# A decoder layer on 8 cores: the way of C, the gate and the first chunks into the scan loop is rebuilt

## The diff under test

C is no longer spread by sixteen broadcasting matmuls and four copies; it is transposed, copied by ScalarE, written to memory (16x128) and read back into all partitions by one DMA on SyncE's queue, ahead of `wout`. GpSimd's first product waits for that load. Softplus of chunk 1 runs right behind that of chunk 0, both du are turned before the first drive, each in a bank of its own, and `du` has four slots. Two gate projections stand before the drives, one behind the first three drives, and the last two in the loop at s = 1 and 2. Silu of the gate, before exp, a bound, ln, exp and a product, is one Silu operation for each half between two table loads, at s = 3. The load of `gw` moves from the end of the diagonals' preparation to s = 8. The second pair's products are halved as well, and the steps of later chunks' preparation and of the first keys move by one or two.

```diff
--- before.py
+++ after.py
@@ -36,12 +36,12 @@
 TILES = KC * BC
 DRING, SRING, PRING, QRING = 3, 4, 4, 4
 LAG, GATED_LAG, OUT_LAG, OUT_FIRST = 3, 2, 3, 20
-HALVED = range(2, DUOS - 3)
-GATED = 4
+HALVED = range(1, DUOS - 3)
+GATED, GATES = 4, 3
 WARM = 5
 LN_EPS, RMS_EPS = 1e-5, 1e-6
 NORM_SCALE = 2.0 ** 20
-EXP_MOST, EXP_TOP = 2.0 ** 120, 80.0
+EXP_TOP = 80.0
 LOG_EXP = "natural_log_exp_and_others"
 
 
@@ -50,7 +50,7 @@
 
 
 LATE_KEYS = [(BC - 1, "ctx"), (BC - 1, "mat")]
-READY_STEP, KEY_STEP = {0: 3, 1: 11}, {0: 5, 1: 19}
+READY_STEP, KEY_STEP = {0: 4, 1: 11}, {0: 5, 1: 19}
 KEY_PLAN = {
     "act": [("ready", 0, 0), ("pos", 0, 8), ("pos", 1, 8), ("pos", 2, 10), ("pos", 3, 10), ("ctx", 0, 13)],
     "dve": [("ready", 0, 2), ("key", 0, 3), ("key", 1, 3), ("key", 2, 5), ("key", 3, 5), ("mat", 0, 15), ("mat", 1, 15)],
@@ -58,8 +58,8 @@
     "pe": [("key", 0, 2), ("key", 1, 2), ("key", 2, 4), ("key", 3, 4), ("pos", 0, 7), ("pos", 1, 7), ("pos", 2, 9),
            ("pos", 3, 9), ("ctx", 0, 11), ("ctx", 1, 11), ("ctx", 2, 12), ("ctx", 3, 12), ("mat", 0, 14), ("mat", 1, 14)]}
 
-PREP = {"pe": {"dt": (-11, 0), "turn": (-6, 3)}, "act": {"soft": (-10, 1), "turn": (-6, 3)},
-        "dve": {"soft": (-10, 1), "du": (-8, 2), "low": (-5, 3)}}
+PREP = {"pe": {"dt": (-10, 1), "turn": (-6, 5)}, "act": {"soft": (-9, 2), "turn": (-6, 5)},
+        "dve": {"soft": (-9, 2), "du": (-8, 4), "low": (-5, 5)}}
 DT_PARTS = [(0, 1), (1, 1)] + [(2 * p, 2) for p in range(1, PAIRS)]
 DT_CHUNKS = [first for first, _ in DT_PARTS] + [DC]
 
@@ -147,11 +147,11 @@
         xt, xs, sg, y = lb("xt", [P, KC, P]), lb("xs", [P, DC, P]), lb("sg", [P, DC, P]), lb("y", [P, DC, P])
         dt = lb("dt", [P, DC, P])
         log1 = lb("log1", [P, 2, 2, P])
-        du = lb("du", [P, 2, P])
+        du = lb("du", [P, 4, P])
         du_t = lb("du_t", [P, 2, 2, BC, P], F32R)
         wx, wdt = lb("wx", [P, DC, 64]), lb("wdt", [P, DI])
         ssm_out, sq, rms = lb("ssm_out", [P, 64]), lb("sq", [P, 64]), lb("rms", [P, 3])
-        tsn, tst = lb("tsn", [P, RK]), lb("tst", [P, P])
+        tsn, tst, c_t = lb("tsn", [P, RK]), lb("tst", [P, P]), lb("c_t", [NS, P])
         b_nrm, c_nrm = lb("b_nrm", [P, NS]), lb("c_nrm", [P, NS])
         b_hi, b_lo = lb("b_hi", [P, BC, NS]), lb("b_lo", [P, BC, NS])
         ctx1 = [lb(f"ctx1{j}", [P, KC, 65]) for j in range(BC)]
@@ -236,6 +235,12 @@
             n = ATT.index(name)
             engine.wait_ge(att_free[n % 2], n // 2 + 1)
 
+        def turned(e):
+            return sum_ps[0] if e == 1 else prep_ps
+
+        def du_slot(e):
+            return 2 * (e % 2)
+
         def pair_slot(p):
             return p % 2
 
@@ -246,6 +251,7 @@
             held = drive_ps[2] if e == 1 else prep_ps
             return [held[:, c * P:(c + 1) * P] for c in range(DT_PARTS[e][1])]
 
+        c_rows = nc.dram_tensor("c_rows", (NS, P), F32, kind="Internal").ap()
         block = whole.enter_context(nc.Block())
 
         @block.sync
@@ -268,6 +274,8 @@
                     load("wo", wo_sb[64 * r:64 * r + 64, c, 64 * r:64 * r + 64], wo[64 * r:64 * r + 64, c, :])
             for j in range(BC):
                 load(f"ctx_t{j}", ctx1[j][:, :, 0:64], ctx_t[j])
+            sp.wait_ge(c_row, 16)
+            load("c_all", c_all[:, :, :], c_rows.partition_broadcast(P))
             load("wout", wout[:, :, :], w_out)
             load("x_res", x1[:, :], x_tok)
             load("us", us_sb[:, :], up_s)
@@ -343,9 +351,6 @@
                     pool.dma_start(dst[:, rows, :], src[:, rows, :]).then_inc(landed[name], 16)
 
 
-            need(pool, f"win{2 * PAIRS - 1}")
-            load_ffn("gw", gw, gate_w)
-
             def diagonals(h, b):
                 some = slice(h * GH, (h + 1) * GH)
                 for part, diag, ready in ((b_hi, diag_hi, b_hi_done), (b_lo, diag_lo, b_lo_done)):
@@ -364,8 +369,8 @@
                 q, b = u // BC, u % BC
                 h = q % NH
                 pool.wait_ge(scan_done, u + 1)
-                if u < NH * BC:
-                    pool.wait_ge(cbc_done, NG // NH * (h + 1))
+                if u == 0:
+                    need(pool, "c_all")
                 if q >= PRING:
                     pool.wait_ge(prod_used, q - PRING + 1)
                 pool.tensor_tensor(prod[:, q % PRING, :, b * L:(b + 1) * L], state[:, u % SRING, :, :],
@@ -396,7 +401,7 @@
                     if s % BC == 0 and s // BC - 1 in HALVED:
                         halve(s // BC - 1)
                 if s == 2 * NH * BC:
-
+                    load_ffn("gw", gw, gate_w)
                     pool.wait_ge(gate_full, 2)
                     pool.memset(wq_pad[:, :, :], 0.0).then_inc(pad_done, 1)
             pool.wait_ge(prod_used, DUOS)
@@ -468,6 +473,10 @@
             act.activation(rms[:, :], rms[:, :], ACT.Exp, scale=-0.5).then_inc(rms_root, 1)
             act.wait_ge(tst_full, 1)
             act.activation(tst[0:RK, :], prep_ps[0:RK, 0:P], ACT.Copy).then_inc(tst_done, 1)
+            act.wait_ge(c_t_full, 1)
+            act.activation(c_t[:, :], drive_ps[0][0:NS, 0:P], ACT.Copy).then_inc(c_t_done, 1)
+            act.wait_ge(c_t_done, 1)
+            act.dma_start(c_rows, c_t[:, :]).then_inc(c_row, 16)
 
             def softplus_log(e):
 
@@ -484,7 +493,7 @@
 
                     act.wait_ge(drive_full, NH * BC * (first - 2))
                 act.activation(du_t[:, pair_slot(first // 2), first % 2:first % 2 + n, :, :],
-                               prep_ps[:, 0:n * BC * P].rearrange("p (c b d) -> p c b d", c=n, b=BC),
+                               turned(e)[:, 0:n * BC * P].rearrange("p (c b d) -> p c b d", c=n, b=BC),
                                ACT.Copy).then_inc(du_t_hi, 1)
 
             def decays(s):
@@ -503,19 +512,14 @@
                         ACT.Exp, scale=neg_a[:, d, h * GH + n:h * GH + n + 1])
                 ins.then_inc(decay_done, 1)
 
-            def gate_exps(h):
-
-                act.wait_ge(gate_full, h + 1)
-                act.activation(sg[:, 4 * h:4 * h + 4, :], att_ps[h][:, :].rearrange("p (c t) -> p c t", c=4),
-                               ACT.Exp, scale=-1.0).then_inc(gate_exp, 1)
-
-            def gate_sigmoids(h):
-
-                part = sg[:, 4 * h:4 * h + 4, :]
-                act.wait_ge(gate_step, h + 1)
-                act.activation(part, part, ACT.Ln, bias=1.0).then_inc(gate_log, 1)
-                act.wait_ge(gate_log, h + 1)
-                act.activation(part, part, ACT.Exp, scale=-1.0).then_inc(gate_sig, 1)
+            def gates():
+
+                act.preload_act_table_set("silu_and_others")
+                for h in range(2):
+                    act.wait_ge(gate_full, h + 1)
+                    act.activation(sg[:, 4 * h:4 * h + 4, :], att_ps[h][:, :].rearrange("p (c t) -> p c t", c=4),
+                                   ACT.Silu).then_inc(gate_done, 1)
+                act.preload_act_table_set(LOG_EXP)
 
             def copy_ucat():
                 held, free = att_filled(act, "ucat")
@@ -542,15 +546,14 @@
                     act.activation(gt[0:65, :], held[0:65, :], ACT.Copy).then_inc(free, 1)
 
             softplus_log(0)
+            softplus_log(1)
             act.wait_ge(neg_step, 2)
             decays(0)
             du_by_token(0)
             decays(1)
-            softplus_log(1)
+            du_by_token(1)
             decays(2)
             decays(3)
-            du_by_token(1)
-            gate_exps(0)
             for s in range(UNITS):
                 if s + 2 * BC < UNITS:
                     decays(s + 2 * BC)
@@ -559,11 +562,8 @@
                         softplus_log(p)
                     if name == "turn":
                         du_by_token(p)
-                if s == 1:
-                    gate_sigmoids(0)
-                    gate_exps(1)
-                if s == 3:
-                    gate_sigmoids(1)
+                if s == GATES:
+                    gates()
                 if s == GATED + 1:
                     copy_ucat()
                 for name, j, c in key_work("act", s):
@@ -688,8 +688,8 @@
             dve.wait_ge(rms_root, 1)
             held = ssm_out
             dve.tensor_scalar(tsn[:, :], held[:, 0:RK], rms[:, 0:1], None, ALU.mult).then_inc(tsn_done, 1)
+            dve.tensor_scalar(c_nrm[:, :], held[:, RK + NS:64], rms[:, 2:3], None, ALU.mult).then_inc(c_done, 1)
             dve.tensor_scalar(b_nrm[:, :], held[:, RK:RK + NS], rms[:, 1:2], None, ALU.mult).then_inc(b_done, 1)
-            dve.tensor_scalar(c_nrm[:, :], held[:, RK + NS:64], rms[:, 2:3], None, ALU.mult).then_inc(c_done, 1)
             def dt_bounded(e):
 
                 first, n = DT_PARTS[e]
@@ -712,33 +712,18 @@
                                                    op0=ALU.add, op1=ALU.max)
                 ins.then_inc(dt_done, 1)
                 dve.wait_ge(dt_done, e + 1)
-                if e > 0:
-                    dve.wait_ge(du_t_full, e)
```

(87 more changed lines are left out.)

## What the kernel has to compute

```python
proj = hidden_states @ W_in.T                 # x: 64 steps per sequence, 1024 channels; gate: 1024
x, gate = proj[..., :D_IN], proj[..., D_IN:]
x = silu(conv4(x) + conv_b)
ts, Bm, Cm = split(x @ W_x.T, (32, 16, 16))   # each then divided by its root mean square
dt = softplus(ts @ W_dt.T + b_dt)
A = -exp(A_log)
def step(state, inp):                         # state: 1024 channels x 16
    dt_t, B_t, C_t, u_t = inp
    dA = exp(dt_t[..., None] * A)
    state = state * dA + (dt_t * u_t)[..., None] * B_t[:, None, :]
    return state, einsum('bdn,bn->bd', state, C_t)
y = (scan(step) + x * D) * silu(gate)
return y @ W_out.T
```

## Where the time went without the edit

| What | us |
|---|---|
| time, median of 3 runs (lowest to highest) | 175.88 (175.59 to 176.45) |
| the profiled execution's own time | 175.67 |
| its span on the core profiled | 174.1 |
| last diagonals of B on GpSimd: start, length | 33.35, 1.03 |
| scans of units 0, 1, 2, 3: start | 31.93, 34.45, 39.97, 42.88 |
| last scan: start | 102.00 |
| TensorE busy in the span | 144.0 (83%) |
| VectorE, ScalarE, GpSimd busy | 113.0, 91.8, 87.1 |

### One profiled run, no edit

How to read it: one execution, slowest core, us unless ns; L and a number is a source line. 1 busy time by engine, 2 the same in 40 slices (tenths; PEclk the granted TensorE clock), 3 DMA queues, 4 the chain that set the end, 5 groups by cost and what they waited for, 6 DMA issues and landing times.

```text
span 174.1 us, 3205 instructions; the slowest of 8 cores (172.6 to 174.1 us)
## 1 busy us (share of the span) xinstructions
PE 144.0 (83%) x865; PEld 112.5 (65%) x865; DVE 113.0 (65%) x218; ACT 91.8 (53%) x251; POOL 87.1 (50%) x95
## 2 busy tenths in 40 slices
PE   0099878895997499799999999895999887999960
PEld 0099767883886278556766888341678844889860
DVE  0007834868999989973999972459886552346462
ACT  0206555849899459974774610027757635144521
POOL 7914029942288799999799991213447000000000
PEclk9999999999699969999999999999699999999998
DMA  3799999999600100000000000299999900000001
GB/s 100 186 290 323 309 309 305 315 294 266 136 4 0 53 11 4 0 4 0 0 0 0 4 2 0 56 306 267 315 296 361 364 2 0 4 0 0 0 4 60
DMA packets 6897, 21.54 MB, mean 124 GB/s; under 512 B 3264, under 2 KB 3776, under 8 KB 5984
## 3 DMA queue, kind: packets, MB, share of 16 engines
q0 software_dynamic: 864, 11.01, 20.4%
q1 hardware_dynamic: 5296, 10.23, 20.4%
q10 hardware_dynamic: 720, 0.09, 0.3%
HBM read 21.07 MB, written 0.26 MB: 123 GB/s over the span
## 4 chain that ended last, share of the span: by engine, by line
PE 63%; DVE 13%; issue 8%; ACT 7%; DMA 4%; POOL 2%; DVEq 1%; SPq 0%; ACTq 0%; POOLq 0%
PE bank L1069 9%; PE bank L1286 7%; PE bank L1044 6%; DMA win<-in_w_in 4%; PE bank L983 4%; PE bank L1078 4%; PE bank L1136 4%; PE bank L1240 4%; DVE state L749 3%; PE bank L1226 3%; PE bank L1218 3%; PE bank L1309 2%; PE bank L1268 2%; PE bank L1024 2%; PE bank L1100 2%
## 5 line engine op out<-in xcount | busy, mean ns | idle before, releaser
L371 POOL TENSOR_TENSOR prod<-state,c_all 128x512 f32<-128x512 f32 x31 | 40.4, 1317 | 11.4 <-DVE state L749 11.4
L500 ACT ACTIVATE decay<-dt,neg_a 128x126 f32<-128x126 f32 x128 | 39.3, 391 | 7.4 <-DVE state L749 6.8
L749 DVE TENSOR_TENSOR_SCAN state<-decay,bank 128x512 f32<-128x512 f32 x32 | 37.9, 1207 | 2.7 <-PE bank L1044 2.4
L1069 PEld LDWEIGHTS bank<-prod,ident 128*128 128x128 f32 x168 | 21.0, 196 | 1.8 <-issue 1.5
L1069 PE MATMUL bank<-prod,ident 128*128 128x128 f32 x168 | 22.0, 279 | 0.0
L1044 PE MATMUL bank<-diag_hi,du_t 128*128 128x512 f32 x32 | 17.1, 533 | 4.5 <-DVE state L749 3.0
L983 PE MATMUL bank<-xt,win 128*128 128x128 f32 x64 | 9.6, 316 | 9.0 <-DMA win<-in_w_in 9.0
L670 DVE SCALAR_TENSOR_TENSOR xs<-bank,cw,xs 128x126 f32<-128x126 f32 (+2 forms) x24 | 6.8, 340 | 14.6 <-ACT xs L443 14.1
L378 POOL TENSOR_TENSOR prod<-prod 128x512 f32<-128x512 f32 x11 | 14.3, 1299 | 1.6
L983 PEld LDWEIGHTS bank<-xt,win 128*128 128x128 f32 x64 | 9.1, 230 | 9.0 <-issue 9.0
L1044 PE MATMUL bank<-diag_lo,du_t 128*128 128x512 f32 x32 | 13.1, 408 | 0.0
(11 more groups left out here) (167 smaller groups left out, 305.1 us busy)
## 6 DMA issues: line engine op xcount, KB each, us to landing
win<-in_w_in SPq DMA_DIRECT2D x8, 512.0 KB, 11.0
gw<-in_gate_w POOLq DMA_DIRECT2D x2, 1792.0 KB, 19.8
uw<-in_up_w POOLq DMA_DIRECT2D x2, 1792.0 KB, 14.4
dw<-in_down_w POOLq DMA_DIRECT2D x2, 1792.0 KB, 20.6
wout<-in_w_out SPq DMA_DIRECT2D x1, 2048.0 KB, 17.5
gs_bc<-in_gate_s SPq DMA_DIRECT2D x1, 896.0 KB, 15.4
c<-in_ctx SPq DMA_DIRECT2D x4, 128.0 KB, 5.1
xt<-in_x_t SPq DMA_DIRECT2D x1, 256.0 KB, 3.7
```

What stands on the lines that cost most here:

```text
L371: pool.tensor_tensor(prod[:, q % PRING, :, b * L:(b + 1) * L], state[:, u % SRING, :, :], c_all[:, h * GH:(h + 1) * GH, b * L:(b + 1) * L] ...
L500: ins = act.activation(decay[:, q % DRING, :, n, 1:L], dt[:, d, :].rearrange("p (b l) -> p b l", b=BC)[:, :, 1:L], ACT.Exp, scale=neg_a[:, ...
L749: dve.tensor_tensor_scan(state[:, u % SRING, :, :].rearrange("p n l -> p (n l)"), decay[:, q % DRING, b, :, :].rearrange("p n l -> p (n l) ...
L1069: mm = pe.matmul(to, ident[:, :], prod[:, q % PRING, n, :], start=False, stop=(h == NH - 1 and n == left - 1))
```

## Forecast, written ahead of the run

Hand-overs were taken to bound the kernel up to about 60 us, TensorE afterwards. 3 us of idle time, 1.95 of broadcasts and about 0.9 of halving, less about 0.4, made 5.5: 175.9 to 170.4 us, range 167.0 to 174.3.

## Measured

Run time went down by 0.5%.

The kernel takes 175.34 us after the change (median of 16 runs, 173.94 to 176.17) and 176.27 us before it, measured beside it. The ratio is 0.995 with a 95% interval of 0.9929 to 0.997: faster by about 0.9 us, where 5.5 us were forecast.

What follows compares the result with a forecast made beforehand.

Steps and rivals of the forecast that it cites:

- about 0.4 lost to the lump on ScalarE: In the lead-in, the gate's work on ScalarE in one piece of nearly 4 us gives back about 0.4 us.
- ScalarE's total work: Gate work on ScalarE stays about equal: six operations exchanged for two and two table loads.
- 3 us of TensorE's idle time that were to vanish: In the 25 us from 35.5, 3 of TensorE's 5.4 idle us go, as drives and scans start earlier.
- the second pair of C broadcasts: On TensorE ahead of drive 2, C's broadcasting matmuls go, taking off 1.95 us.
- the halved sums: Halving the second product takes off about 0.9 us.
- bound by hand-overs: Up to about 60 us, hand-overs between engines set the pace; afterwards TensorE does.
- the risk of that DMA in the landing of C itself: C's broadcast read lands late, products start at 44 or later, kernel about 178 us; slower given chance 0.08.
- 34 to 36 was forecast: C's 1 MB broadcast read lands at 34 to 36 us, when GpSimd comes free of its diagonals.
- 35.5 was forecast: Scan 3 on VectorE starts near 35.5 us instead of 42.88, with both chunks' du turned together.
- The stretch from 60.5 and the tail: Behind 60.5 us VectorE and GpSimd have slack to keep up; the tail from 110 us doesn't change.

## Looking back

### Why the prediction missed

The forecast was 170.4 us, 5.5 below before; 0.9 us came. Measured, the kernel after takes 175.34 us. The gains below are given twice, against that number, which was not measured beside the trial kernels, and by the ratios to the kernel before.

**The main cause** is the order of ScalarE's program around the scan of unit 6. The change turns the du of chunks 2 and 3 (dt times x, from which TensorE makes the drives) two steps later than before, and so ScalarE's copy of it out of PSUM stands behind the gate's silu, 3.7 us in one piece, the decays of two units and the casts of the first keys. VectorE, which has its half of that copy ahead of unit 6's scan, idles 6.12 us on the slowest core (4.8 to 6.6 on the eight), just after the lead-in had brought the scans 6.6 us forward. With that copy alone moved one step earlier on ScalarE, ahead of the casts and the decays of unit 9, the kernel took 171.81 us, 3.5 us less (2.9 by the ratios); with the preparation's old steps put back alone, 171.92. In both the kernel after and the one with the copy moved, it is 124.0 to 125.3 us from VectorE's half of the copy to the end of the span, on every core: the time follows that operation. In the Trainium skill, PSUM — Partial Sum Buffer, section "Engine vs sequencer instructions", the queues of ScalarE, VectorE and GpSimd are strictly first in, first out. The trace agrees: VectorE's scan of unit 6 needed nothing from the copy and started 0.04 us after VectorE's half of it ended.

**The step that failed** is the term for what is lost on ScalarE: "about 0.4 lost to the lump on ScalarE". The prediction compared ScalarE's total work, which is indeed about equal, and priced nothing but the lump; the copy of du, which the same change puts two steps later in that queue, it put at nothing without a reason. In place of 0.4 us the runs showed a wait of 6.12 us, of which moving the copy gave back 3.5 (2.9 by the ratios) with the lump still ahead of it. The gate's work before came in six operations of about 0.6 us with other work between them; one piece of 3.7 us (table load 1.28, two Silu 1.08, table load 1.28) delays what stands behind it. How much of the time is the lump's alone is not shown. Without its two table loads, 2.6 us shorter (the silu is then not computed), and with `wout` loaded later in both kernels, VectorE's wait on most cores fell from 4.8 to between 2.2 and 3.5 us, and the median core's span by about 1.3 us, but the kernel's time stayed (173.67 and 173.56 us), as the casts now waited for their loads. Moving the lump is no cure either: with the copy one step earlier, the lump three loop steps later and the attention's first use of the gate's banks two steps later, the kernel took 175.15 us, because softplus and the attention's first bank stood behind the lump there. In the Trainium skill, ScalarE: Activation LUTs, section "What ACT_TABLE_LOAD costs", a switch of table set is put at about 1283 ns for the load and 1380 ns of drain, 2.66 us in all. The trace agrees on the load (1.28 us) and shows no drain beside these two: the whole lump of two loads and two operations is 3.67 us, where an estimate by the page's sum would be 5.3 for the two switches alone. The measurement decides here.

**The sum itself** mixed two kinds of time. To 3 us of TensorE's idle time that were to vanish it added about 2.9 us of TensorE's own work (1.95 for the second pair of C broadcasts, 0.9 for the halved sums), in a stretch that the prediction itself calls bound by hand-overs, where less work shortens nothing unless a wait ends earlier. Of the sixteen instructions of that pair of broadcasts only four run behind 35.5 us, in the stretch that the sum is about. TensorE's work there did fall by 3.1 us, close to the 2.9, but that match is luck: the stretch held ten scans before and eight after. And the idle time of a fixed stretch doesn't give the time: with the old steps put back TensorE was busy 19.57 of the 25 us, exactly as before the change, in a kernel 4 us faster.

**A step that was left out**: SyncE's queue now waits for C's store until 26.79 us, so the 2 MB of `wout` behind the 1 MB read of C go out at 27.18 in place of 18.96, and they stand ahead of the first keys' loads. The keys' casts on ScalarE waited 1.1 us for them on the slowest core and nothing on the quickest. With `wout` alone issued behind them the kernel took 173.56 us, 1.8 us less (1.2 by the ratios). It is not a second sum to add: with the old steps put back it gave only 0.4 us (171.57 in place of 171.92), less than these runs can tell. The prediction looked for the risk of that DMA in the landing of C itself.

**What held**: C landed in time on the slowest core. Its read took 6.3 us, from 26.79, so about 33.1, where 34 to 36 was forecast, and GpSimd came free at 33.9. On three other cores the first product waited 0.75 to 2.62 us for it. The far slower broadcast that was feared (15.4 us for 896 KB before) did not come. The scans did come early: that of unit 3 at 36.77 where 35.5 was forecast and 42.88 before, that of unit 5 7.3 us ahead. The stretch from 60.5 and the tail are unchanged: from the last output projection to the end it is 64.4 us in both. TensorE's idle time in the 25 us from 35.5, meant to close from 5.4 us to 2.4, opened to 8.5 instead.

**What stays open**: the best kernel tried, old steps and later `wout`, took 171.57 us, still 1.2 us above the forecast. Where that lies is open. No run puts the gate's old form back alone, so what the exchange for Silu costs or brings by itself isn't known. Nor does one move VectorE's half of the copy behind the scan of unit 6, which would leave ScalarE's order as it is.

### What to carry to other kernels

Equal busy time is not equal cost: when scattered short operations of an engine become one piece, go through what stands behind it in that engine's program and ask who waits for each, and with how much slack. When the lead-in of a software pipeline gets faster, preparation for later stages that is tied to fixed steps must move with it; here it moved the other way, and the lead was spent waiting for it. Don't add work that is removed to idle time that vanishes, where waits set the pace. And a chain of waits names the last releaser only: the load it named for 4% of the span was worth 1.8 us, the engine queue beside it 3.5 (1.2 and 2.9 by the ratios).

### What the runs showed of the hardware that was not expected

TensorE's granted clock was 0.57 of full speed (1.2 GHz for most of the stretch) from 49.2 to 54.0 us in the kernel after, behind 6.2 us in which TensorE was busy 0.31 us. Eight matmuls of the sums took 1.92 us there and 1.06 us from 54.82, where the granted clock was 1.00 (2.4 GHz). The kernel before had 1.00 from 49.2 to 54.0, but 0.59 from 43.10 to 44.75, behind 2.1 us in which TensorE was busy 0.70. That the lower clock cost little in the kernel after is argued, not shown: VectorE was busy 4.74 of those 4.80 us.

The two broadcast reads of the kernel after are about equal in size, and one took 6.3 us (1024 KB) and the other 15.1 (896 KB), the second with the 3.5 MB of `dw` issued beside it. What else is on the queues, not the broadcast, is the likelier reason; no run here tests it.
